# The second expert layer routed by groups while its input is still being mixed, with half of its shared MLP moved behind the last expert tile

**Profiler page.** The page is one execution under the profiler, slowest core; times in us unless marked ns, Lnnn a source line. Parts: engine busy times, 40 slices in busy tenths (PEclk is TensorE's granted clock), DMA queues, the critical chain, the costliest instruction groups (busy, mean ns, idle before and its releaser), DMA issues.

```text
span 623.9 us, 10751 instructions
## 1 busy us (share of the span) xinstructions
PE 539.0 (86%) x3442; PEld 360.1 (58%) x3442; DVE 343.9 (55%) x1005; ACT 221.1 (35%) x442; POOL 314.9 (50%) x316
## 2 busy tenths in 40 slices
PE   3899999999899698997799999999939558959980
PEld 1566667676666554635577777777724444437750
DVE  6787888889785678411244444444405945123434
ACT  3266766757766132110133333332210232102320
POOL 2230241255325324776877777777741304778750
PEclk9989999999999789999699999999978759979995
DMA  8310110500000080000388888888636000816935
GB/s 294 130 35 3 36 35 2 180 1 3 1 3 1 21 256 1 1 2 11 88 267 266 261 259 261 268 255 260 203 118 249 1 1 7 271 54 207 313 119 203
DMA packets 40752, 77.14 MB, mean 124 GB/s; under 512 B 8802, under 2 KB 16682, under 8 KB 40576
## 3 DMA queue, kind: packets, MB, share of 16 engines
q1 hardware_dynamic: 31680, 63.82, 31.6%
q0 software_dynamic: 9024, 12.72, 6.7%
HBM read 69.79 MB, written 14.57 MB: 135 GB/s over the span
## 4 chain that ended last, share of the span: by engine, by line
PE 66%; POOL 9%; DVE 8%; DMA 8%; issue 5%; ACT 2%; SPq 0%; POOLq 0%; DVEq 0%; ACTq 0%
PE bank L1702 15%; PE bank L1720 10%; PE bank L1521 10%; POOL table L518 8%; PE bank L1507 6%; PE bank L1536 5%; PE bank L1674 4%; PE bank L1422 3%; PE bank L1710 3%; PE bank L1692 3%; PE bank L1430 2%; DMA stage<-rows_x,table_sb 2%; DMA stage<-token_y 2%; DMA token_y<-stage,table_sb 2%; DVE st L1134 1%
## 5 line engine op out<-in xcount | busy, mean ns | idle before, releaser
L1702 PE MATMUL bank<-stage 128*128 128x352 f32 x312 | 110.8, 479 | 0.5
L529 POOL DMA_INDIRECT token_y<-stage,table_sb x78 | 79.4, 1018 | 30.5 <-issue 19.0
L523 POOL DMA_INDIRECT stage<-rows_x,table_sb x78 | 79.9, 1024 | 27.9 <-issue 19.2
L786 DVE CUSTOM_DVE_ANT_0 stage<-bank,stage 128x512 f32<-128x512 f32 x128 | 80.8, 687 | 17.1 <-PE bank L1507 14.5
L1247 ACT ACTIVATE stage<-bank 128x512 f32<-128x512 f32 x128 | 69.7, 599 | 48.4 <-PE bank L1521 48.4
L1720 PE MATMUL bank<-stage,e_hT 88*128 88x256 f32 x312 | 81.4, 383 | 1.0 <-DVE e_hT L1071 1.0
L1521 PEld LDWEIGHTS bank<-ident,stage 128*128 128x128 f32 x512 | 55.5, 141 | 35.5 <-issue 33.0
L1064 DVE TENSOR_TENSOR e_h<-e_act,bank 128x176 f32<-128x176 f32 x78 | 26.3, 338 | 85.8 <-ACT e_act L1329 85.8
L1521 PE MATMUL bank<-ident,stage 128*128 128x128 f32 x512 | 70.4, 280 | 3.1 <-ACT stage L1247 2.7
L1720 PEld LDWEIGHTS bank<-stage,e_hT 88*128 88x128 f32 x312 | 60.0, 193 | 22.7 <-DVE e_hT L1071 1.5
L1674 PE MATMUL bank<-xnT,sh_in 128*128 128x512 f32 (+2 forms) x144 | 67.1, 623 | 0.0
(11 more groups left out here) (220 smaller groups left out, 721.5 us busy)
## 6 DMA issues: line engine op xcount, KB each, us to landing
stage<-in_w SPq DMA_DIRECT2D x30, 704.0 KB, 9.5
stage<-in_w SPq DMA_DIRECT2D x48, 352.0 KB, 4.2
stage<-token_y SPq DMA_DIRECT2D x4, 1024.0 KB, 8.0
stage<-in_w SPq DMA_DIRECT2D x18, 176.0 KB
stage<-in_ctxT SPq DMA_DIRECT2D x4, 512.0 KB, 5.7
stage<-in_mask SPq DMA_DIRECT2D x4, 512.0 KB, 7.9
rows_x<-xn SPq DMA_DIRECT2D x8, 256.0 KB, 7.8
stage<-token_y SPq DMA_DIRECT2D x4, 512.0 KB, 5.7
```

What stands on the lines that cost most here:

```text
L523: gp.indirect_dma_start(out=xg[:, u, :], out_offset=None, in_=xn_dram[y.n][:, :], in_offset=bass.IndirectOffsetOnAxis(column[:, 0:1], 0), ...
L529: gp.indirect_dma_start(out=y_dram[y.n][:, :], out_offset=bass.IndirectOffsetOnAxis(column[:, 1:2], 0), in_=e_y[:, u, :], in_offset=None, ...
L786: V.tensor_tensor_reduce(out=z_sb[:, s % 2, j, :], in0=bank[j][:], in1=mask[:, b % 2, k // 4, :], scale=-1.0, scalar=BIG, op0=ALU.add, op1 ...
L1702: last = M.matmul(bank[2 + u % 2][:, 0:2 * I_EXP], xgT[:, u, c, :], w13[:, u, c, :], start=(c == 0), stop=(c == CC - 1))
```

**Timings so far.**

| | us |
|---|---|
| median of 3 runs | 626.51 |
| the profiled execution | 625.65 (span 623.9, granted clock 0.93) |
| TensorE busy / VectorE busy / GpSimd busy / ScalarE busy | 539.0 / 343.9 / 314.9 / 221.1 |
| mixing, from the first sums' statistics to the last shift (VectorE) | 474.5 to 503.5 |
| shift of each group ready to be used (VectorE) | 484.7, 491.4, 498.2, 503.5 |
| second router on VectorE, first copy to the slots | 511.2 to 525.7 |
| sixteen scatters into the second table (GpSimd) | 527.3 to 547.3 |
| second layer's expert tiles on TensorE | 554.0 to 606.4 |
| last addition of the result ends (VectorE) | 621.3 |

**Task.**

```python
x = x + tanh(g_xattn[0]) * xattn0(layernorm(x), ctx, mask, ...)   # 16 heads, int8-coded projections
x = x + tanh(g_ffn[0])   * ffn0(layernorm(x), ...)    # 60 experts, top 4, shared MLP 704 wide
x = x + tanh(g_xattn[1]) * xattn1(layernorm(x), ...)  # Z + one summary row per batch, then layernorm
x = x + tanh(g_ffn[1])   * ffn1(layernorm(x), ...)    # 8 experts, top 2, shared MLP 352 wide

def ffn1(X):                                # X: 1024 tokens x 256, fp32
    scores = sigmoid(X @ gate_w.T)
    _, idx = top_k(scores + router_bias, 2)
    w = take_along_axis(scores, idx); w = w / clip(sum(w), 1e-12)
    y[e] = (silu(X @ W1[e]) * (X @ W3[e])) @ W2[e]      # 256 -> 176 -> 256
    return sum_e gate[e] * y[e] + (silu(X @ sw1.T) * (X @ sw3.T)) @ sw2.T
```

**Patch.** In the second layer a table now has a row per position and a column per expert, so that a slot is position times 8 plus expert and needs no counts. `choose` and `place` route two tiles at a time within the mixing loop, and GpSimd scatters a group's entries between the roots of later groups. Each expert tile's column is read from the table by itself, at an expert and a chunk that the queue loads as values. The first half of the shared MLP runs within mixing and is added directly; the second half (three up blocks and four down tiles) stands behind the last expert tile on all engines, and the final sum waits for it. The stores of the normed rows move ahead of the plan.

```diff
...
-        self.cols = 64 if own_tiles else self.tiles
-        self.entries = TOK * self.cols if own_tiles else P * self.cols
+        self.cols = 64 if own_tiles else experts
+        self.width = 64 if own_tiles else self.tiles
+        self.entries = (TOK if own_tiles else TOK + P) * self.cols
         self.w_inc = 16 if own_tiles else 32
...
+                def column(t, e, j, signal):
+                    sp.dma_start(table[y.n][:, t, :], tab_dram[y.n].rearrange("(j p c) w -> j p c w", p=P, c=y.cols)
+                                 [bass.ds(j, 1), :, bass.ds(e, 1), :].rearrange("j p c w -> p (j c) w")).then_inc(f[signal], 16)
+                def chunks(p):
+                    return [sp.value_load(chunk[0:1, bass.ds(p * 2 + h, 1)], min_val=0, max_val=NT) for h in range(2)]
...
+                    for q in range(B):
+                        sp.wait_ge(f["x_ready"], q + 1)
+                        store_rows(y, q * QT, (q + 1) * QT)
                     sp.wait_ge(f["plan_ready"], 1)
+                early = []
                 for p in range(PAIRS):
                     own = None if y.own else owners(p)
+                    if not y.own:
+                        early.append((own, chunks(p)))
                     load_w(w13, wi, p, p, "ld_w13_", own)
                     load_w(w2, wo, p, p, "ld_w2_", own)
                 if y.own:
...
+                                 tab_dram[y.n][0:P * y.cols, :].rearrange("(p c) w -> p (c w)", p=P)).then_inc(f["tab_ld"], 16)
                 else:
-                    for q in range(B):
-                        sp.wait_ge(f["x_ready"], q + 1)
-                        store_rows(y, q * QT, (q + 1) * QT)
-                sp.wait_ge(f["scattered"], 16 * NT * y.K)
-                sp.dma_start(table[y.n][:].rearrange("p c w -> p (c w)"),
-                             tab_dram[y.n][0:P * y.cols, :].rearrange("(p c) w -> p (c w)", p=P)).then_inc(f["tab_ld"], 16)
+                    for t in range(2 * PAIRS):
+                        column(t, early[t // 2][0][t % 2], early[t // 2][1][t % 2], "tab_ld" if t < PAIRS else "tab_b")
+                    for p in range(PAIRS, 2 * PAIRS):
+                        own, part_of = owners(p), chunks(p)
+                        for h in range(2):
+                            column(2 * p + h, own[h], part_of[h], "tab_c")
 
                 def pair(p, s):
                     own = None if y.own else owners(p + PAIRS)
                     sp.wait_ge(f["y_full"], p * 2 + 2)
                     load_w(w2, wo, p + PAIRS, s, "ld_w2_", own)
...
+                def columns_of_pair(p):
+                    own, part_of = owners(p), chunks(p)
+                    d = p - 2 * PAIRS
+                    if d > 1:
+                        sp.wait_ge(f[f"tab_d{d % 2}"], 32 * (d // 2))
+                    for h in range(2):
+                        column(2 * p + h, own[h], part_of[h], f"tab_d{d % 2}")
                 turns = (pairs - PAIRS) // PAIRS
-                with sp.Fori(0, turns) as it:
-                    for u in range(PAIRS):
-                        pair(it * PAIRS + u, u)
-                for p in range(turns * PAIRS, pairs - PAIRS):
+                if y.own:
+                    with sp.Fori(0, turns) as it:
+                        for u in range(PAIRS):
+                            pair(it * PAIRS + u, u)
+                for p in range(turns * PAIRS if y.own else 0, pairs - PAIRS):
                     pair(p, p % PAIRS)
+                    if not y.own:
+                        columns_of_pair(p + 2 * PAIRS)
                 if y.last_round:
                     n = sp.value_load(nextra[0:1, 0:1], min_val=0, max_val=y.tiles)
                     with sp.If(n > y.main):
...
                 gp.wait_ge(f["rows_st"], 16 * B)
-                gp.wait_ge(f["tab_ld"], 16)
+                gp.wait_ge(f["tab_ld"], 16 if y.own else 16 * PAIRS)
                 for t in range(NB):
                     fetch_tile(t)
 
-                gp.wait_ge(f["sh_free"], HT)
-                step.done(gp.tensor_scalar(sh_y[:], sh_y[:], tg[:, 2 + y.n:3 + y.n], None, ALU.mult))
-                gp.tensor_tensor(x_sb[:, 0:HT, :], x_sb[:, 0:HT, :], sh_y[:], ALU.add).then_inc(f["shared_added"], 1)
+                if y.own:
+                    gp.wait_ge(f["sh_free"], HT)
+                    step.done(gp.tensor_scalar(sh_y[:], sh_y[:], tg[:, 2 + y.n:3 + y.n], None, ALU.mult))
+                    gp.tensor_tensor(x_sb[:, 0:HT, :], x_sb[:, 0:HT, :], sh_y[:], ALU.add).then_inc(f["shared_added"], 1)
                 for t in range(NB, 9):
                     gp.wait_ge(f["xT2_full"], t - NB + 1)
...
+                gp.wait_ge(blank, 32)
                 for g in range(B):
+                    ready = []
+                    if g > 1:
+                        ready = [(t, k) for t in range((g - 2) * QT, (g - 1) * QT) for k in range(L1.K)]
                     root(g, 3 * g + 2)
+                    if ready:
+                        gp.wait_ge(fs[1]["slots_ready"], g - 1)
+                        enter(L1, *ready[0])
                     if g + 1 < B:
                         root(g + 1, 3 * g + 3)
+                    if ready:
+                        enter(L1, *ready[1])
                     root(g, min(3 * g + 4, 3 * B))
+                    for t, k in ready[2:]:
+                        enter(L1, t, k)
+                for g in range(B - 2, B):
+                    gp.wait_ge(fs[1]["slots_ready"], g + 1)
+                    for t in range(g * QT, (g + 1) * QT):
+                        for k in range(L1.K):
+                            enter(L1, t, k)
 
             dispatch(L0)
             experts(L0)
             mixing()
-            dispatch(L1)
             experts(L1)
 
...
+            def choose(g):
+                f, E, K = fs[1], L1.E, L1.K
+                lo, hi = g * QT, (g + 1) * QT
+                pr, pk = probs[:, lo:hi, 0:E], picks[:, lo:hi, 0:E]
+                dve.wait_ge(f["r_act"], g + 1)
+                step.done(V.tensor_scalar(pr, pr, 1.0, None, ALU.add))
+                step.done(V.reciprocal(pr, pr))
+                step.done(V.tensor_tensor(pk, pr, bc(scal[:, 5:5 + E], 1, QT), ALU.add))
+                for i in range(lo, hi):
+                    step.add(V.max(top8[:, i, :], picks[:, i, 0:E]))
+                step.wait()
+                for i in range(lo, hi):
+                    step.add(V.max_index(idx8[:, i, :], top8[:, i, :], picks[:, i, 0:E]))
+                step.wait()
+                step.done(V.tensor_copy(idxf[:, lo:hi, :], idx8[:, lo:hi, :]))
+                for k in range(K):
+                    step.add(V.tensor_tensor(hot[:, lo:hi, k, 0:E], bc(iota_e[:, 0:E], 1, QT), bc(idxf[:, lo:hi, k], 2, E), ALU.is_equal))
+                step.wait()
+                V.tensor_tensor(member[:, lo:hi, 0:E], hot[:, lo:hi, 0, 0:E], hot[:, lo:hi, 1, 0:E], ALU.add).then_inc(f["mem_ready"], 1)
+                for k in range(K):
+                    step.add(V.tensor_tensor(hot2[:, lo:hi, k, 0:E], hot[:, lo:hi, k, 0:E], pr, ALU.mult))
+                step.wait()
+                for k in range(K):
+                    step.add(V.tensor_reduce(wts[:, lo:hi, k], hot2[:, lo:hi, k, 0:E], AX.X, ALU.add))
+                step.wait()
+                r = rsm[:, lo:hi]
+                step.done(V.tensor_tensor(r, wts[:, lo:hi, 0], wts[:, lo:hi, 1], ALU.add))
+                step.done(V.tensor_scalar(r, r, 1e-12, None, ALU.max))
+                step.done(V.reciprocal(r, r))
+                step.add(V.scalar_tensor_tensor(out=entry[1][:].bitcast(F32)[:, lo:hi, :, 2], in0=wts[:, lo:hi, 0:K], scalar=tg[:, 3:4],
+                                                in1=bc(r, 2, K), op0=ALU.mult, op1=ALU.mult))
+            def place(g):
+                f, E, K = fs[1], L1.E, L1.K
+                lo, hi = g * QT, (g + 1) * QT
+                pb = posb[:, lo:hi, 0:E]
+                dve.wait_ge(f["pos_full"], g + 1)
+                step.done(V.scalar_tensor_tensor(out=pb, in0=bank[7][:, lo * E:hi * E].rearrange("p (t e) -> p t e", e=E), scalar=float(L1.cols),
+                                                 in1=bc(iota_e[:, 0:E], 1, QT), op0=ALU.mult, op1=ALU.add))
+                for k in range(K):
+                    step.add(V.tensor_tensor(hot[:, lo:hi, k, 0:E], hot[:, lo:hi, k, 0:E], pb, ALU.mult))
+                step.wait()
+                for k in range(K):
+                    step.add(V.tensor_reduce(slotf[:, lo:hi, k], hot[:, lo:hi, k, 0:E], AX.X, ALU.add))
+                step.wait()
+                V.tensor_copy(slot[:, lo:hi, 0:K], slotf[:, lo:hi, 0:K]).then_inc(f["slots_ready"], 1)
...
+            def gate_up(m):
+                f, nch = fs[1], len(L1.chunks)
+                c, n = m % nch, L1.chunks[m % nch][1]
+                if m == nch:
+                    dve.wait_ge(f["sh_full"], HT)
+                dve.wait_ge(f["up_act"], m + 1)
```

(257 more changed lines are left out.)

54 lines of the change are left out of this document (16 added, 38 removed).

**Effect.** New time over old: 1.028, so slower.

The changed kernel took 643.33 us (median of 4 runs, 643.06 to 644.21) against 627.4 us for the kernel before (median of 4); the ratio is 1.028, 95% interval 1.025 to 1.032. The profiled execution's span is 641.5 us against 623.9, 17.6 us more.

| | before | after | more |
|---|---|---|---|
| start to the first tile's first TensorE instruction | 554.0 | 554.4 | 0.4 |
| expert tiles of the second layer on TensorE | 52.4 (to 606.4) | 60.0 (to 614.4) | 7.6 |
| last tile's end to the end of the span | 17.5 | 27.1 | 9.6 |

The account below looks back on a forecast made before the run. The prediction took a chain through four engines (plan, queue's weight loads, GpSimd's scatters, first gather) as the bound. The shared half behind the last tile made the span 633.5 us instead of 623.9; forecast 635 us, range 627 to 641.

Parts of the forecast that it names:

- the direction: Whole kernel: slower by over 1% at chance 0.65, within 1% 0.29, faster by over 1% 0.06.
- the size: Whole kernel: 635 us predicted, range 627 to 641, with the span 9.6 us more.
- The tail: Behind the last tile (606.4): shared half's 17.9 us ends near 624.3, final addition about 6.6 us instead of 3.3; 9.6 us more.
- The start: Up to the first gather: expected at 549 to 553 us, a gain of 2 us at most, or a loss.
- Routing was to lengthen mixing: In mixing, VectorE busy 21.1 of 22 us: 5 to 6 us per group of two, two groups within mixing.
- Taking the scatters off the chain: Ahead of the first gather: most scatters leave the chain, ending near 536, with the plan last, near 534.
- The step that failed: Expert tiles: last tile's end kept at 606.4 us, with no cost for value loads in the 633.5 us span.
- The sum: Span: last tile 606.4, shared half to 624.3, final addition about 6.6 us, last store 2.6 us; 633.5 instead of 623.9.
- a clause: Behind the 633.5 us span: an earlier gather gives some back, value loads may cost as much again.

**Why the direction was right and the size too small.**

**The main cause.** The change lost 16 us by two separate costs, which together were larger than that. First, the half of the shared MLP that stood behind the last expert tile cost about 11 us: with it put back ahead of the tiles, and nothing else changed, the kernel took 632.3 us instead of 643.3. Second, the queue that issues the transfers had to load an expert and a chunk for every tile as values, one after the other: with constants in their place and all transfers kept, it took 632.2 us, again 11 us less. With both edits it took 618.5 us, 25 us less than the changed kernel and 1.2% less than the kernel before (interval 0.6 to 1.7%).

**The tail was forecast right.** The prediction added the up-projections, the product, the down-projections and the sum of all eight tiles behind the last tile's end and came to 9.6 us more. The profiled execution shows 27.1 us from the last tile to the end where it was 17.5. Moved to the end in the kernel before, without any of the rest, the half lengthened the span from 623.9 to 633.6 us in the profiled executions; the medians say 7.0 us (3 to 11). Ahead of the tiles it had been free: TensorE had nothing else to do while the table was being scattered and read.

**The start was forecast right in its sum, not in its parts.** The prediction put the last slots near 529, the plan near 534, the end of the scatters near 536 and the first gather at 549 to 553 us. They came at 528.7, 532.3, 533.7 and 551.4. That the last slots came on time was luck in part. Routing was to lengthen mixing by 10 to 12 us, with 2 us more for scatters, and to take 10 to 12 us behind mixing's last shift. The last shift was ready at 512.6, only 9.1 us later than before, but the last slots came 16.1 us behind it. In that stretch the first half of the shared MLP stood in the way: ScalarE took up the last group at 516.4, behind a Silu that had waited for an up block, and TensorE began that group's transposes at 519.1, when its up blocks were done (before the change they began 1.3 us after the last shift). No run moves these blocks, so what they cost the first gather stays open.

Taking the scatters off the chain (the last starts at 532.8 instead of 546.4) gained nothing, because the plan now ends later (532.3 instead of 527.5) and twelve weight loads with their values stand between it and the columns. Without value loads the first gather came at 547.9 instead of 551.4.

**The step that failed.** The sum took the stretch of the expert tiles as unchanged at 52.4 us; only a clause said that value loads might take back what an earlier gather gives. The tiles took 60.0 us. Of the 7.6 us more, 6.1 lie between the third tile's up-projection and the end and come from the queue. In each turn of its loop, which serves two tiles, the queue now loads six values and issues six transfers, where it loaded two and issued four: a turn took 7.1 us, while TensorE needs 5.0 for its two tiles. The weights of later pairs came late, and TensorE waited 5.0 us for them in four stops. With constants instead of values a turn took 5.0 us, the waits for weights were gone, and the tiles took 52.0 us, with the same column transfers; from the third up-projection on they took 41.3 us, as in the kernel before, instead of 47.4. So the loading of values is the cause of these 6.1 us, and the small transfers are not.

The other 1.5 us lie ahead of the third tile's up-projection, and the sum had no term for them: most of them is a table load of ScalarE, 1.28 us, which the change left to the first tile. With the half of the shared MLP back ahead of the tiles it had left them.

In the profile a value load shows as a fetch of 0.27 us and register work of 0.15 us, and such loads follow each other at about 0.56 us. The Trainium skill, "DMA: Bandwidth & Descriptors", section "Latency and other measured facts", gives a floor of about 600 ns for a tensor_load. The trace comes near it by the start-to-start distance of 0.56 us, but the load instruction itself took 0.27 us, which lies below that floor; here the measured figures decide.

**What the rest of the change is worth.** With neither of the two costs, the first gather starts at 545.8 us against 551.1 before, and the span is 7.5 us shorter than before's (616.4 against 623.9): the first tile begins 1.6 us earlier, the tiles take 47.7 us instead of 52.4, and the tail is 1.3 us shorter. All 4.7 us of the tiles lie ahead of the third up-projection, which begins 6.4 us after the first tile's start instead of 11.1 us. The first two up-projections took 1.20 and 1.19 us instead of 2.36 and 2.35, which is 2.3 us, and TensorE no longer waited 1.2 us for rows between its first transposes; the rest was not divided further. TensorE comes to the tiles out of the shared half with the first rows landed, at a granted clock of 1.00 in 552 to 575 us, where the kernel before had 0.76 in 554 to 575.

This run does not measure routing within mixing alone. It also does without the value loads that the kernel before has (six ahead of the first tile, two in each turn), and since its experts and chunks are constants, its time is not that of a kernel which routes any input. No run separates these.

**What to carry to other kernels.**

A queue that issues transfers is an engine with a budget: count its value loads and issues per turn of the loop and set the sum against the time of the bounding engine, above all where one table read becomes a read per tile. Work that sits in another chain's waiting time is free only there: before moving it, look for the last engine to end, since behind the last tile it is paid in full. When a long step is taken off a chain (here scatters worth 13.6 us), follow the new chain to the consumer, as the step behind it may be waiting for something that the change made later.

**What the runs showed of the hardware.**

Column loads of 2 KB issued behind twelve weight loads landed 6.1 us after their issue in the median when the queue issued all of them at once, and 1.9 us when value loads had stretched the issue of the weights; so without value loads the columns were issued 5.5 us after the plan's end instead of 13.9, but the first gather came only 3.5 us earlier. In the stretch 530 to 554 us the granted clock was 0.64 in the changed kernel, where TensorE was busy 5.3 of 24 us, and its first two up-projections of the tiles took 2.36 and 2.35 us in the chain; later ones took 1.19. With the shared half put back and no values loaded, TensorE was busy 19.6 of 22 us from 530 to 552, the granted clock was 0.99, and the tiles began at full clock after a stop of 0.6 us.

Work ahead of the tiles alone did not bring that. In the kernel before, TensorE was busy 18.4 us of 530 to 554 at a granted clock of 0.99, then stood still for 4.3 us, and the first two up-projections took 2.36 and 2.35 us. With the half put back but the values still loaded it stood still for 1.2 us just ahead of the tiles, and twice for 0.7 us within the first transposes; the first up-projection took 2.36 us and the second 1.19.
